# Two graph layers on eight cores: the masks of three query blocks transposed by DMA instead of by TensorE

## The chip, the cores and the metric

One Trainium2 chip, eight cores. Each core computes one of the eight batch elements with the same program and shares nothing with the others but the memory stacks. The time is the device time of the slowest core, in microseconds (us). The profiled times below are from the slowest core, core 7.

An engine name in a row is TensorE (PE, with PEld for its weight loads), VectorE (DVE), ScalarE (ACT), GpSimd (POOL) or SyncE (SP). A lower-case q behind a name means that engine's queue of instructions that issue DMAs.

## What is computed

Input `x` is 8 x 2048 x 256 in float32, `adj` is a symmetric 2048 x 2048 matrix of zeros and ones in int32. Two layers follow each other, each with a residual and a layer norm:

```
layer 0: q, k, v = x Wq', x Wk', x Wv' (+ biases), 4 heads of 64
         s = clip(q k' / 8, -10, 10);  s = -10 where adj == 0
         y = LN(softmax(s) v Wo' + bo + x) * gamma + beta
         x1 = LN(x + y)
layer 1: h = x1 W;  e = leaky_relu(s1[:, None] + s2[None, :]), masked by adj
         out = LN(x1 + softmax(e) h)
```

The mask `adj` is the same for all cores, all heads and both layers. The kernel doesn't rely on its symmetry.

## The kernel before

The queries are cut into 4 blocks of 512 (`NB`, `BLK`), each of 4 tiles of 128; the keys into 16 tiles of 128 (`MT`). Scores are kept transposed, keys on partitions and queries in columns, so the mask is needed with keys on partitions. It is held for the whole kernel in `limit`, 128 x 16 x 2048 in bfloat16: for key tile m and all queries, +CLIP where there is an edge and -CLIP where there is none. One VectorE instruction per key tile and head pair (`clip`, L868) clamps the scores from below and takes the minimum with `limit`.

**Layer 0 is `attend(n, first)`**, once for each query block n, written out by hand for each engine as 16 slots u = 0 to 15. In a slot two steps t = 2p and 2p + 1 are worked on (p = 16 n + u; a step is a key tile for one pair of heads):

- TensorE (L1431): `score` of the two steps, then `pv` of the steps of two slots earlier (`LAG` = 2), then odd work, among it `transpose_adj`.
- VectorE: `recip` and `scale` of the output of three slots earlier, then `clip` of the two steps.
- ScalarE (L678): odd work, among it `make_limit`, then `exps` of the two steps.
- GpSimd (L522): `rest` of a step (the low half of the probabilities, for 12 of 16 key tiles), `accumulate`, the loads of later masks, `rest` of the next step.

`probs` has 6 buffers (`SLOTS`), so the engines can be three slots apart. Each engine works in its written order; a waiting instruction holds all behind it.

**The masks' way.** GpSimd's queue loads mask rows with queries on partitions, from int32 to bfloat16. Block n's rows (n = 0 to 2) are parked in `limit`, in the columns of block n + 1: block n can only be put in place once block n - 1's rows, which lie there, are transposed. Block 3's rows come as eight halves of a tile through four small buffers (`small_stages`, loaded in `load_adj_half`, L431, the later ones by `load_more`, L514). A block is transposed in 8 units u, (tile t, half h) = (u % 4, u // 4) by `adj_part`; half h covers key tiles 8 h to 8 h + 7. `transpose_adj(n, u)` (L1269) is 8 TensorE transposes of 128 x 128 into the PSUM bank C, and `make_limit(n, u)` (L617) is one ScalarE activation of 128 x 1024 from that bank into `limit`, scale 2 CLIP and bias -CLIP. Units of block 0 run before and in the first slots of `attend(0)`. Units of block n + 1 run in `attend(n)`: the transposes in slots 5 to 11 and 14 of block 0 (`FIRST_ADJ`), in slots 0, 7 to 11, 14 and 15 of blocks 1 and 2 (`ADJ`), and `make_limit` one slot later. So `attend(3)` has no transposes and, but for the last unit of block 3 in slot 0, no `make_limit`. `clip(n, 0)` waits for the first four units of its block, `clip(n, 8)` for all eight.

**SyncE** issues the loads of x and the weights and then runs `batch()` (L373). There it waits for `wa_made`, two columns that VectorE makes for layer 1 in slot 8 of `attend(0)` (L827), because the scratch of that work lies in `xin`. Behind it come `load_residual(0)`, and in a loop over n `load_residual(n + 1)`, a wait for the layer norm of block n, and the store of that block's `x1` into `x1s`, which overlays Q.

**Layer 1** (`gat`) starts when `attend(3)` is over and reads `limit` as it is.

The wait that stands ahead of all later work of SyncE, and the mask's scaling:

```
sp.wait_ge(wa_made, 1)                                   # L381, SyncE, in batch()
load_residual(0)
...
act.wait_ge(adj_T, n * 2 * NT + u + 1)                   # L620, ScalarE, in make_limit(n, u)
```

Of the kernel before, what the change touches and what calls it, by code (L numbers as in the profile page):

```python
# [34 lines left out]
def adj_resnorm_kernel(nc, x, adj, Wq, bq, Wk, bk, Wv, bv, Wo, bo, gamma, beta, W1, a1, out):  # L35
# [36 lines left out]
    with ExitStack() as ctx:  # L72
# [3 lines left out]
        def sem(name):  # L76
            return ctx.enter_context(nc.semaphore(name))
# [103 lines left out]
        wa_made, w1_hi, w1_split, bias_made = sem("wa_made"), sem("w1_hi"), sem("w1_split"), sem("bias_made")  # L181
        adj_in = [sem(f"adj_in{n}") for n in range(NB - 1)] + [sem(f"adj_in3_{i}") for i in range(len(small_stages))]
        adj_T, lim_made = sem("adj_T"), sem("lim_made")
        x_in = [sem(f"x_in{n}") for n in range(NB)]
        x0_in = [sem(f"x0_in_half{h}") for h in range(2)]
        xT_psum, xT_hi, xT_split = sem("xT_psum"), sem("xT_hi"), sem("xT_split")
# [145 lines left out]


        SLOT = 2 * CH
        FIRST_ADJ = (5, 6, 7, 8, 9, 10, 11, 14)
        FIRST_LIMITS = {0: (2, 3), 1: (4,), 2: (5,), 3: (6,), 4: (7,)}
        ADJ = (0, 7, 8, 9, 10, 11, 14, 15)

        @block.sync
        def _(sp):  # L340
# [32 lines left out]
            def batch():  # L373

                sp.wait_ge(xT_psum, NB + AHEAD)
                sp.dma_start(w1f[:, :, 0:F], W1.rearrange("(t p) f -> p t f", p=P)).then_inc(w1_in, 16)
                for i in range(2):
                    sp.dma_start(abc[:, i, :], a1[i * F:(i + 1) * F, :].rearrange("f a -> a f").to_broadcast([P, F])).then_inc(w1_in, 16)  # L380
                sp.wait_ge(wa_made, 1)  # L381
                sp.wait_ge(xT_psum, NB + AHEAD)
                def load_residual(n):

                    sp.wait_ge(mix_read, n * 2)
                    sp.wait_ge(res_made, n * 2)
                    sp.dma_start(xres[:, :, :], x_v[n]).then_inc(res_in, 16)

                load_residual(0)
                for n in range(0, NB):  # L390
                    if n < NB - 1:
                        load_residual(n + 1)
                    sp.wait_ge(ln_done[1], (n + 1) * 2)
                    if n == NB - 3:
                        sp.wait_ge(adj_T, NB * 2 * NT)
# [12 lines left out]
        def _(pool):  # L408
# [197 lines left out]
        def _(act):  # L606
# [10 lines left out]
            def make_limit(n, u):  # L617

                t, h = adj_part(u)
                act.wait_ge(adj_T, n * 2 * NT + u + 1)  # L620
                if n == 0:
                    act.activation(limit[:, u * KT:(u + 1) * KT, 0:BLK], lim_tile(n, u).rearrange("p (m c) -> p m c", c=BLK),
                                   ACT.Identity, scale=2 * CLIP, bias=floor[:, 0:1]).then_inc(lim_made, 1)
                    return
                act.activation(limit[:, h * (MT // 2):(h + 1) * (MT // 2), n * BLK + t * P:n * BLK + (t + 1) * P],
                               lim_tile(n, u).rearrange("p (m c) -> p m c", c=P), ACT.Identity,
                               scale=2 * CLIP, bias=floor[:, 0:1]).then_inc(lim_made, 1)

            def qk_value(n, w):

# [46 lines left out]

            def attend(n, first):  # L678

                adj = FIRST_ADJ if first else ADJ  # L680
                for u in range(SLOT):
                    if first and u - 1 in FIRST_LIMITS:
                        for i in FIRST_LIMITS[u - 1]:
                            make_limit(0, i)
                    if first and u == 9:
                        w1_value()
                    if n > 1 and u == 0:
                        make_limit(n, 2 * NT - 1)
                    if n < NB - 1 and u - 1 in adj:
                        make_limit(n + 1, adj.index(u - 1))  # L690
                    if n > 1 and u < 2:
                        normalise(1, n - 2, u, x1t)
                    if n > 1 and u in (2, 3):
# [566 lines left out]
        def _(pe):  # L1260
# [7 lines left out]

            def transpose_adj(n, u):  # L1269

                t, h = adj_part(u)
                if n < NB - 1:
                    pe.wait_ge(adj_in[n], NT * 16)
                else:
                    pe.wait_ge(adj_in[NB - 1 + u % 4], 16 * (u // 4 + 1))
                if n > 0:
                    pe.wait_ge(lim_made, n * 2 * NT + u)
                elif u >= 2:
                    pe.wait_ge(lim_made, u - 1 + (u > 5))
                if n == 1 and u == 2 * NT - 1:  # L1280
                    pe.wait_ge(cT_split, 1)
                if n > 1 and u == 0:
                    pe.wait_ge(cT_split, 2 * (n - 2) + 1)
                if n > 1 and u == 1:
                    pe.wait_ge(mix_read, 2 * (n - 1))
                if n > 1 and u == 6:
                    pe.wait_ge(cT_split, 2 * (n - 1) + 1)
                for m in range(MT // 2):
                    part = adj_stage(n, t, h * (MT // 2) + m) if n > 0 else adj_stage(n, m % NT, u * KT + m // NT)
# [91 lines left out]
            def mix_T(n, o):  # L1381

                g = n
                pe.wait_ge(summed, adds((n * 2 + o + 1) * CH) + AHEAD)
                if g == NB - 1 and o == 1:
                    pe.wait_ge(cT_split, g * 2 + 1)
                elif o == 1:
                    pe.wait_ge(x1T_split, 2 * g + AHEAD)
                    if g < NB - 2:
                        pe.wait_ge(lim_made, (g + 2) * 2 * NT + 1)  # L1390
                else:
                    if g > 0:
                        pe.wait_ge(mix_read, g * 2)
                    if g < NB - 1:
                        pe.wait_ge(lim_made, (g + 2) * 2 * NT - 1 - (g > 0))
# [17 lines left out]
            def x1T(n, h):  # L1413
# [3 lines left out]
                    pe.wait_ge(o_scaled, TB // 2)  # L1417
                if n < NB - 2:
                    pe.wait_ge(cT_split, (n + 1) * 2 + 1)
                    pe.wait_ge(lim_made, min((n + 3) * 2 * NT + 1, NB * 2 * NT))  # L1420
# [10 lines left out]
            def attend(n, first):  # L1431


                adj = FIRST_ADJ if first else ADJ
                for u in range(SLOT):
                    p = n * SLOT + u
                    score(n, 2 * u, no_wait=p == 0)
# [214 lines left out]
```

## Time and profile before

| | us |
|---|---|
| median of 3 runs | 490.71 (490.4 to 505.2) |
| the profiled execution's own time | 488.68 |
| its span, slowest core (first to last instruction) | 486.8 |
| spans of the eight cores | 484.4 to 486.8 |
| layer 0 blocks 0 to 3, from first clip to first clip | 68.7, 69.1, 70.0, about 66 |
| layer 1 with its lead-in | 322 to 487 |

The span is 1.9 us shorter than the execution's own time, which is 2.0 us below the median. Busy shares over the span are 91% for TensorE, 82% for VectorE, 72% for GpSimd and 65% for ScalarE. A share over the whole span mixes the start, the four blocks of `attend` and layer 1; the stretches by block in the rows below show each for itself. Times in the rows count from the span's start.

### The profile page before, as it was taken

What the parts mean: (1) busy time and instruction counts of PE and PEld (TensorE: products, weight loads), DVE (VectorE), ACT (ScalarE), POOL (GpSimd) and SP (SyncE); (2) the same over time, 40 slices, a digit from 0 to 9 for tenths busy, and PEclk for the clock granted to TensorE, in tenths of its full rate; (3) what the DMA queues carried; (4) which work ended last, traced back from release to release, by engine and by line L of the source; (5) the groups of instructions that cost most, each with busy time, mean ns of one, the idle gap of its engine ahead of it and who ended that gap; (6) DMA issues with size and microseconds to landing.
All of it is one profiled execution on the core that took longest, in us unless ns stands there. A gap on an engine that the chain in (4) does not pass through costs nothing.

```text
span 486.8 us, 12426 instructions; the slowest of 8 cores (484.4 to 486.8 us)
## 1 busy us (share of the span) xinstructions
PE 442.2 (91%) x5261; PEld 318.7 (65%) x5261; DVE 400.8 (82%) x712; ACT 317.8 (65%) x405; POOL 350.5 (72%) x300
## 2 busy tenths in 40 slices
PE   6998999999999989999989999889669999999992
PEld 3564766777776766777666767578336776676782
DVE  2446799999989898999899999988999898884734
ACT  2335867867648858658777647455347867869770
POOL 1243879889898899998899798888835555564661
PEclk9899999999999999999999999999999999999998
DMA  7998700851001024103111010001100000100102
GB/s 151 171 148 120 106 1 2 132 73 17 3 2 44 3 44 82 30 2 67 24 23 46 1 46 1 1 1 44 44 1 1 1 1 2 43 1 1 45 0 86
DMA packets 17254, 19.66 MB, mean 40 GB/s; under 512 B 1328, under 2 KB 15664, under 8 KB 17200
## 3 DMA queue, kind: packets, MB, share of 16 engines
q0 software_dynamic: 7488, 8.39, 12.6%
q1 hardware_dynamic: 9168, 9.97, 7.7%
q8 instruction: 41, 0.67, 0.5%
q10 hardware_dynamic: 544, 0.52, 0.4%
q14 instruction: 13, 0.11, 0.1%
HBM read 23.07 MB, written 2.10 MB: 52 GB/s over the span
## 4 chain that ended last, share of the span: by engine, by line
PE 47%; DVE 28%; ACT 10%; POOL 9%; issue 6%; POOLq 0%; ACTq 0%; DVEq 0%
PE R L1377 9%; PE S L1346 9%; DVE probs L876 9%; POOL prest L480 5%; PE S L1298 4%; PE R L1298 4%; DVE R L1060 4%; PE S L1500 3%; PE S L1501 3%; PE S L1502 3%; PE R L1373 3%; ACT probs L645 3%; DVE st L912 2%; DVE probs L1157 2%; PE R L1374 2%
## 5 line engine op out<-in xcount | busy, mean ns | idle before, releaser
L480 POOL TENSOR_TENSOR prest<-probs 128x1024 f16<-128x1024 f32 x96 | 182.6, 1916 | 37.8 <-ACT probs L645 37.5
L645 ACT ACTIVATE probs<-probs,lift 128x1024 f32<-128x1024 f32 x128 | 145.7, 1151 | 80.4 <-DVE probs L876 80.1
L876 DVE SCALAR_TENSOR_TENSOR probs<-S,limit 128x1024 f32<-128x1024 f32 x128 | 151.3, 1215 | 2.1 <-PE S L1346 1.9
L1346 PE MATMUL S<-Q,K 64*128 64x512 f16 x768 | 96.4, 378 | 10.1 <-DVE probs L876 8.8
L1373 PE MATMUL R<-V,probs 128*128 128x65 f16 x768 | 100.7, 194 | 4.1 <-DVE osb L903 1.6
L1373 PEld LDWEIGHTS R<-V,probs 128*128 128x128 bf16 x768 | 83.6, 113 | 29.9 <-issue 18.2
L1374 PE MATMUL R<-V,probs 128*128 128x64 f16 x768 | 100.6, 194 | 0.0
L1375 PE MATMUL R<-V,prest 128*128 128x65 f16 x768 | 99.4, 192 | 0.0
L1377 PE MATMUL R<-V,probs 128*128 128x65 f32 x512 | 89.7, 288 | 0.0
L1377 PEld LDWEIGHTS R<-V,probs 128*128 128x128 f32 x512 | 76.7, 190 | 0.0
L1375 PEld LDWEIGHTS R<-V,prest 128*128 128x128 f16 x768 | 72.4, 99 | 0.0
L251 POOL TENSOR_TENSOR prest<-probs 128x1024 f16<-128x1024 f32 x24 | 45.4, 1893 | 37.2 <-ACT probs L753 37.2
L1374 PEld LDWEIGHTS R<-V,probs 128*128 128x128 bf16 x768 | 72.0, 98 | 0.0
L1502 PE MATMUL S<-V,prest 128*128 128x257 f16 x256 | 69.5, 271 | 0.0
L1346 PEld LDWEIGHTS S<-Q,K 64*128 64x128 f16 x768 | 30.8, 94 | 51.6 <-DVE probs L876 17.3
L1500 PE MATMUL S<-V,probs 128*128 128x257 f16 x192 | 52.3, 272 | 1.2 <-DVE r L1119 1.2
L1501 PE MATMUL S<-V,probs 128*128 128x256 f16 x192 | 52.8, 275 | 0.0
L714 ACT ACTIVATE R<-K,s 128x512 f32<-128x512 f32 x64 | 43.0, 680 | 10.7 <-DVE probs L1157 10.6
L1060 DVE SCALAR_TENSOR_TENSOR R<-limit,s,R 128x512 f32<-128x512 bf16 x56 | 42.0, 751 | 1.4 <-ACT s L664 0.6
L1157 DVE SCALAR_TENSOR_TENSOR probs<-limit,R 128x512 f32<-128x512 bf16 x48 | 32.7, 683 | 11.7 <-PE R L1479 11.3
L753 ACT ACTIVATE probs<-probs,g_lift 128x1024 f32<-128x1024 f32 x24 | 27.6, 1150 | 11.8 <-DVE probs L1157 11.8
L474 POOL TENSOR_TENSOR ctxs<-ctxs,osb 128x512 f32<-128x512 f32 x24 | 31.0, 1291 | 2.5 <-DVE osb L908 2.5
(180 smaller groups left out, 777.5 us busy)
## 6 DMA issues: line engine op xcount, KB each, us to landing
limit<-adj POOLq DMA_DIRECT2D x12, 512.0 KB, 11.6
xin<-x SPq DMA_DIRECT2D x4, 512.0 KB, 3.9
Q<-x1t SPq DMA_DIRECT2D x4, 512.0 KB, 2.9
out<-x1t SPq DMA_DIRECT2D x3, 512.0 KB, 2.9
probs<-x SPq DMA_DIRECT2D x2, 512.0 KB, 14.9
Q<-adj POOLq DMA_DIRECT2D x4, 256.0 KB, 4.2
xin<-x SPq DMA_DIRECT2D x2, 256.0 KB, 4.6
x1t<-x SPq DMA_DIRECT2D x1, 512.0 KB, 12.4
```

Source lines behind the costliest of these rows:

```text
L480: pool.tensor_tensor(prest[:, t % SLOTS, :, :], probs[:, t % SLOTS, :, :], pbf[:, t % SLOTS, :, :], ALU.subtract).then_inc(pool_rest_made, 1)
L645: act.activation(probs[:, t % SLOTS, :, :], probs[:, t % SLOTS, :, :], ACT.Exp, scale=1.0 / SC, bias=lift[:, 0:1]).then_inc(exped, 1)
L876: dve.scalar_tensor_tensor(probs[:, t % SLOTS, :, :], S[:, t % 2, :, :], -CLIP, limit[:, tile(t), blk(n)].unsqueeze(1).to_broadcast([P, 2, ...
L1060: dve.scalar_tensor_tensor(r, limit[:, m, blk(n)], s12[:, m, 1:2], r, ALU.min, ALU.max).then_inc(run_step, 1)
L1346: last = pe.matmul(S[:, t % 2, e, :], lhsT=K[rows_e, kk, o, m * P:(m + 1) * P], rhs=Q[rows_e, n, qk * FT + o, :], start=(kk, qk) == passes ...
L1373: pe.matmul(o, lhsT=hi, rhs=Vp[:, m, 0, h, :], start=i == 0, stop=False)
L1374: pe.matmul(o[:, 0:DH], lhsT=hi, rhs=Vp[:, m, 1, h, 0:DH], start=False, stop=False)
L1375: last = pe.matmul(o, lhsT=rest, rhs=Vp[:, m, 0, h, :], start=False, stop=i == KT - 1)
L1377: last = pe.matmul(o, lhsT=probs[:, slot, e, cols], rhs=V[:, m, h * DV:(h + 1) * DV], start=i == 0, stop=i == KT - 1)
L1500: pe.matmul(acc[:, 0:F + 1], lhsT=hi, rhs=Vg[:, m, 0, 0:F + 1], start=first, stop=False)
L1501: pe.matmul(acc[:, 1:F + 1], lhsT=hi, rhs=Vg[:, m, 1, 1:F + 1], start=False, stop=False)
L1502: last = pe.matmul(acc[:, 0:F + 1], lhsT=lo, rhs=Vg[:, m, 0, 0:F + 1], start=False, stop=end)
```

## The change

The masks of blocks 1 to 3 no longer pass through TensorE and PSUM. SyncE issues DMA transposes from SBUF to SBUF that put the zeros and ones, transposed, at their place in `limit`; ScalarE then scales them there in place. Block 0 is done as before.

- `turn(n)`, n = 1, 2: 16 DMA transposes of 128 x 512 (128 KB each), first the 8 of half 0 (semaphore `turned[n][0]`), then the 8 of half 1. `turn(1)` waits for all of block 0's TensorE transposes, `turn(2)` for all of `turn(1)` (`all_turned`).
- `turn_half(u)`: block 3, one DMA transpose of 128 x 1024 (256 KB) for each of the eight units.
- In SyncE's order `turn(1)`, `all_turned(1)` and `turn(2)` stand behind `wa_made` and `load_residual(0)`; the halves of block 3 stand between the residual loads and the stores of `x1`.
- `make_limit(n, u)`, n > 0, waits for all 8 DMAs of its half (block 3: for its one DMA), and stands in slots 8, 9, 11, 12, 13, 14, 15 and in slot 0 of its own block (`LIMITS`), in `attend(0)` too.
- `load_more` waits for the DMA transpose of the unit whose buffer it reuses. TensorE's waits that kept PSUM bank C apart for masks and the output projection go.

```diff
-        FIRST_ADJ = (5, 6, 7, 8, 9, 10, 11, 14)
+        LIMITS = (8, 9, 11, 12, 13, 14, 15)
-        ADJ = (0, 7, 8, 9, 10, 11, 14, 15)
...
                 sp.wait_ge(wa_made, 1)
                 sp.wait_ge(xT_psum, NB + AHEAD)
+                def turn(n):
+                    sp.wait_ge(adj_in[n], NT * 16)
+                    for h in range(2):
+                        for t in range(NT):
+                            for c in (2 * h, 2 * h + 1):
+                                sp.dma_start_transpose(
+                                    limit[:, c * NT:(c + 1) * NT, n * BLK + t * P:n * BLK + (t + 1) * P],
+                                    limit[:, t * NT + c, (n + 1) * BLK:(n + 2) * BLK]).then_inc(turned[n][h], 16)
+                def turn_half(u):
+                    t, h = adj_part(u)
+                    sp.wait_ge(adj_in[NB - 1 + u % 4], 16 * (u // 4 + 1))
+                    sp.dma_start_transpose(
+                        limit[:, h * (MT // 2):(h + 1) * (MT // 2), (NB - 1) * BLK + t * P:(NB - 1) * BLK + (t + 1) * P],
+                        small_stages[u % len(small_stages)]).then_inc(turned3[u], 16)
+                def all_turned(n):
+                    for h in range(2):
+                        sp.wait_ge(turned[n][h], 2 * NT * 16)
...
                 load_residual(0)
+                sp.wait_ge(adj_T, 2 * NT)
+                turn(1)
+                all_turned(1)
+                turn(2)
                 for n in range(0, NB):
+                    if n == 1:
+                        for u in (2, 3, 4):
+                            turn_half(u)
                     if n < NB - 1:
                         load_residual(n + 1)
+                    if n == 0:
+                        all_turned(2)
+                        for u in (0, 1):
+                            turn_half(u)
+                    if n == 1:
+                        for u in (5, 6, 7):
+                            turn_half(u)
                     sp.wait_ge(ln_done[1], (n + 1) * 2)
...
-                pool.wait_ge(adj_T, (NB - 1) * 2 * NT + u - 3)
+                pool.wait_ge(turned3[u - 4], 16)
...
             def make_limit(n, u):
-                act.wait_ge(adj_T, n * 2 * NT + u + 1)
...
+                if n < NB - 1:
+                    act.wait_ge(turned[n][h], 2 * NT * 16)
+                else:
+                    act.wait_ge(turned3[u], 16)
+                part = limit[:, h * (MT // 2):(h + 1) * (MT // 2), n * BLK + t * P:n * BLK + (t + 1) * P]
+                act.activation(part, part, ACT.Identity, scale=2 * CLIP, bias=floor[:, 0:1]).then_inc(lim_made, 1)
...
-                    if n > 1 and u == 0:
+                    if n > 0 and u == 0:
                         make_limit(n, 2 * NT - 1)
-                    if n < NB - 1 and u - 1 in adj:
-                        make_limit(n + 1, adj.index(u - 1))
+                    if n < NB - 1 and u in LIMITS:
+                        make_limit(n + 1, LIMITS.index(u))
...
-                    if n < NB - 1 and u in adj:
-                        transpose_adj(n + 1, adj.index(u))
```

## Rows read from the trace of the kernel before

**Rows 1.** Page part 1, whole span: busy us, share, instructions by engine.
```profile
PE 442.2 (91%) x5261; PEld 318.7 (65%) x5261; DVE 400.8 (82%) x712; ACT 317.8 (65%) x405; POOL 350.5 (72%) x300
```

**Rows 2.** Busy by stretch, blocks 2, 3: length, five engines, clock, DMA.
```profile
185.63:255.65 70.02, 66.87 (x1011) 49.08 (x1008) 64.56 (x105) 50.16 (x52) 63.52 (x45) 1.00 0.23 40
255.65:322.00 66.35, 61.20 (x893) 44.10 (x889) 62.07 (x97) 40.94 (x43) 57.61 (x36) 1.00 0.05 18
```

**Rows 3.** Block 2's stretch, identity transposes alone: PE, PEld, DVE, POOL.
```profile
185.63:255.65 70.02, 4.87 (x64) 3.94 (x64) 0.00 (x0) 0.00 (x0) 1.00 0.23 40
```

**Rows 4.** Timeline (start, duration): clips, slots 10, 11, 15, blocks 2, 3.
```profile
228.53 2.35 DVE L876 SCALAR_TENSOR_TENSOR probs<-S,limit 128x1024 f32<-128x1024 f32 x2
232.35 2.36 DVE L876 SCALAR_TENSOR_TENSOR probs<-S,limit 128x1024 f32<-128x1024 f32 x2 [0.27 <-PE S L1346]
250.67 2.35 DVE L876 SCALAR_TENSOR_TENSOR probs<-S,limit 128x1024 f32<-128x1024 f32 x2
...
298.54 2.35 DVE L876 SCALAR_TENSOR_TENSOR probs<-S,limit 128x1024 f32<-128x1024 f32 x2
301.64 2.35 DVE L876 SCALAR_TENSOR_TENSOR probs<-S,limit 128x1024 f32<-128x1024 f32 x2
319.95 2.35 DVE L876 SCALAR_TENSOR_TENSOR probs<-S,limit 128x1024 f32<-128x1024 f32 x2
```

**Rows 5.** End chain (start, length), block 0: one transposes' unit.
```profile
90.74 0.45 PE R L1290 x8
```

**Rows 6.** Waits of SyncE's queue: total us, times, longest.
```profile
SPq L387 <- DVE x1t L827: 50.6, 1, 50.6
```

**Rows 7.** Timeline, SyncE and TensorE: the wait's end; block 0's last transposes.
```profile
88.24 0.38 SPq L387 DMA_DIRECT2D xin<-x  x1
...
66.59 0.61 PE L1290 MATMUL R<-identb,limit 128*128 128x128 bf16 x8 [0.76 <-ACT limit L622]
```

**Rows 8.** Timeline, ScalarE, block 0: slot 8's activation, exponentials of 8, 13.
```profile
83.50 1.10 ACT L625 ACTIVATE limit<-R,floor 128x1024 bf16<-128x1024 bf16 x1
...
85.92 2.28 ACT L645 ACTIVATE probs<-probs,lift 128x1024 f32<-128x1024 f32 x2 [1.33 <-DVE probs L876]
...
106.01 1.15 ACT L645 ACTIVATE probs<-probs,lift 128x1024 f32<-128x1024 f32 x1 [1.42 <-DVE probs L876]
```

**Rows 9.** DMA: packets, MB, share of 16 engines; issues, us to landing.
```profile
q1 hardware_dynamic: 9168, 9.97, 7.7%
...
xin<-x SPq DMA_DIRECT2D x4, 512.0 KB, 3.9
Q<-x1t SPq DMA_DIRECT2D x4, 512.0 KB, 2.9
Q<-adj POOLq DMA_DIRECT2D x4, 256.0 KB, 4.2
```

**Rows 10.** Timeline, TensorE: first matmul of slot 10's pv, block 0.
```profile
92.52 0.20 PE L1373 MATMUL R<-V,probs 128*128 128x65 f16 x1
```

**Rows 11.** By line: duration ns min/median/max, first and last start.
```profile
L480 POOL TENSOR_TENSOR prest<-probs x96: 1882/1893/2692, 50.3 to 323.0; 128x1024 f16<-128x1024 f32 x96
...
L429 POOL DMA_DIRECT2D limit<-adj x12: 740/769/1003, 16.9 to 105.0; - x12
```

**Rows 12.** TensorE near the start: a pause (timeline), the stretch behind it.
```profile
10.99 0.69 PE L1298 MATMUL S<-xTh,WTh 128*128 128x512 f16 x2 [2.06 <-DVE WTl L813]
...
13.00:16.00 3.00, 3.00 (x14) 1.55 (x13) 0.00 (x0) 0.46 (x1) 0.00 (x0) 0.70 0.95 293
```

**Rows 13.** Timeline, ScalarE, block 2: idle before exponentials, slots 13, 14.
```profile
243.79 1.15 ACT L645 ACTIVATE probs<-probs,lift 128x1024 f32<-128x1024 f32 x1 [2.44 <-DVE probs L876]
...
248.81 2.28 ACT L645 ACTIVATE probs<-probs,lift 128x1024 f32<-128x1024 f32 x2 [2.14 <-DVE probs L876]
```

**Rows 14.** Timeline, GpSimd, ScalarE: block 3's last load; the norm after it.
```profile
243.72 0.57 POOL L435 DMA_DIRECT2D Q<-adj  x1
...
255.76 0.60 ACT L675 ACTIVATE x1t<-r,nmr,rs 128x256 f32<-128x256 f32 x1 [0.56 <-DVE nmr L939]
```

More of the change, by code:

```diff
@@ L183, in adj_resnorm_kernel @@
         adj_T, lim_made = sem("adj_T"), sem("lim_made")
+        turned = {n: [sem(f"adj{n}_turned_half{h}") for h in range(2)] for n in range(1, NB - 1)}
+        turned3 = [sem(f"adj3_turned{u}") for u in range(2 * NT)]
         x_in = [sem(f"x_in{n}") for n in range(NB)]
@@ L389, in batch @@
                 load_residual(0)
+                sp.wait_ge(adj_T, 2 * NT)
+                turn(1)
+                all_turned(1)
+                turn(2)
                 for n in range(0, NB):
+                    if n == 1:
+                        for u in (2, 3, 4):
+                            turn_half(u)
                     if n < NB - 1:
                         load_residual(n + 1)
+                    if n == 0:
[5 more added lines that the diff above has]
+                            turn_half(u)
                     sp.wait_ge(ln_done[1], (n + 1) * 2)
                     if n == NB - 3:
-                        sp.wait_ge(adj_T, NB * 2 * NT)
+                        for u in (2, 3, 6, 7):
+                            sp.wait_ge(turned3[u], 16)
                     sp.dma_start(x1s[:, n, :, :], x1t[:, :, :]).then_inc(x1_saved, 16)
@@ L619, in make_limit @@
                 t, h = adj_part(u)
-                act.wait_ge(adj_T, n * 2 * NT + u + 1)
                 if n == 0:
+                    act.wait_ge(adj_T, u + 1)
                     act.activation(limit[:, u * KT:(u + 1) * KT, 0:BLK], lim_tile(n, u).rearrange("p (m c) -> p m c", c=BLK),
@@ L624, in make_limit @@
                     return
-                act.activation(limit[:, h * (MT // 2):(h + 1) * (MT // 2), n * BLK + t * P:n * BLK + (t + 1) * P],
-                               lim_tile(n, u).rearrange("p (m c) -> p m c", c=P), ACT.Identity,
-                               scale=2 * CLIP, bias=floor[:, 0:1]).then_inc(lim_made, 1)
+                if n < NB - 1:
[4 more added lines that the diff above has]
+                act.activation(part, part, ACT.Identity, scale=2 * CLIP, bias=floor[:, 0:1]).then_inc(lim_made, 1)
             def qk_value(n, w):
@@ L678, in attend @@
             def attend(n, first):
-                adj = FIRST_ADJ if first else ADJ
                 for u in range(SLOT):
@@ L1269, in transpose_adj @@
             def transpose_adj(n, u):
[L1271 to L1278, printed above, removed]
-                    pe.wait_ge(lim_made, u - 1 + (u > 5))
[L1280 to L1287, printed above, removed]
+                pe.wait_ge(adj_in[n], NT * 16)
+                if u >= 2:
+                    pe.wait_ge(lim_made, u - 1 + (u > 5))
                 for m in range(MT // 2):
-                    part = adj_stage(n, t, h * (MT // 2) + m) if n > 0 else adj_stage(n, m % NT, u * KT + m // NT)
+                    part = adj_stage(n, m % NT, u * KT + m // NT)
                     last = pe.transpose(lim_tile(n, u)[:, m * P:(m + 1) * P], part, identb[:, :])
@@ L1387, in mix_T @@
                 elif o == 1:
+                    pe.wait_ge(cT_split, g * 2 + 1)
                     pe.wait_ge(x1T_split, 2 * g + AHEAD)
-                    if g < NB - 2:
-                        pe.wait_ge(lim_made, (g + 2) * 2 * NT + 1)
-                else:
[L1392 to L1395, printed above, removed]
+                elif g > 0:
+                    pe.wait_ge(mix_read, g * 2)
+                else:
+                    pe.wait_ge(lim_made, 2 * NT)
                 for t in range(NT):
@@ L1419, in x1T @@
                     pe.wait_ge(cT_split, (n + 1) * 2 + 1)
-                    pe.wait_ge(lim_made, min((n + 3) * 2 * NT + 1, NB * 2 * NT))
                     pe.wait_ge(x1T_split, 2 * n + h + AHEAD)
@@ L1431, in attend @@
             def attend(n, first):
-                adj = FIRST_ADJ if first else ADJ
                 for u in range(SLOT):
```

## Prediction, written before the result was known

> **What bounds the kernel now.** I read the busy shares first. TensorE is busy 91% of the span and VectorE 82% [rows 1], which makes the transposes on TensorE look expensive. A share over the whole span can't price them, so the stretches by block come next. In block 2 TensorE is busy 66.9 of 70.0 us, VectorE 64.6 and GpSimd 63.5 [rows 2]: three engines near their limit, in a pipeline three slots deep. Only 4.87 us of TensorE's time there are transposes, 64 of them [rows 3].
>
> The trace holds an experiment on just this. Block 3 has no transposes and all but no mask activations, and otherwise the work of block 2. Its first clip is where its stretch begins. From there to the clip of slot 10 block 2 takes 228.53 - 185.63 = 42.90 us and block 3 298.54 - 255.65 = 42.89; slot 10 takes 3.82 against 3.10; from slot 11 to slot 15 it is 18.32 against 18.31 [rows 2, 4]. So all transposes and mask activations of a block cost 0.72 us, in one slot. The rest lies beside VectorE and GpSimd, though the chain that ended last shows units of transposes in block 0, of 0.45 us each [rows 5].
>
> **What the change removes.** 24 units of 8 TensorE transposes, 24 x 0.45 = 10.8 us of the engine. By the comparison of blocks at most 0.72 us a block is gained, 2.2 us for three. The activation of slot 10 moves away, but slot 11 keeps its own beside a layer norm. I take a third, 0.7 us, bounds 0 and 2.2; the 10.8 us are a rival.
>
> **What it adds on ScalarE.** The 24 activations stay, now from SBUF in place. One took 1.10 us from PSUM [rows 8]; the exponential of as many elements from SBUF takes 1.15 us [rows 13]. Those 0.05 us are hidden by ScalarE's idle time. The new places in slots 13 and 14 have 2.44 and 2.14 us of idle time ahead of the exponentials [rows 13], more than the 1.1 us they take; without that cover each would cost about 1.1 us a block. Slots 1 and 10 lose theirs.
>
> **Where SyncE stands.** `turn(1)` needs block 0's TensorE transposes, done at about 67 us [rows 7]. But it stands behind `wa_made`: SyncE waits 50.6 us for VectorE's L827 [rows 6] and issues `load_residual(0)` at 88.24 us [rows 7]. No DMA transpose can start before 88.6 us. ScalarE's in-order place for the first mask activation of block 1 is slot 8, where the old one ran at 83.50 and the exponentials had to start at 85.92 [rows 8]. **ScalarE will stand there until all 8 DMAs of half 0 have landed.** Behind it wait the exponentials of slot 8, then `rest` on GpSimd, then `pv` of slot 10 on TensorE, then `recip` on VectorE. There is no deadlock: `wa_made` needs only clips whose `probs` buffers are free.
>
> **The price of one DMA transpose, d.** No row shows one; the bounds come from the nearest rows [rows 9]. Below: one issue on SyncE's queue, 0.38 us [rows 7]. Above: a whole SBUF-to-SBUF store of 512 KB from issue to landing, 2.9 us, with nothing overlapped. Between them, SyncE's queue took 7.7% of 16 x 486.8 us, 600 us of DMA engine time, for 9.97 MB in 9168 packets, 65 ns each. By bytes 128 KB are 7.9 us over 16 engines, 0.49 us; if each of its 512 rows of 256 bytes costs a packet, 512 x 65 ns / 16 = 2.1 us. I take the middle by ratio, 1.0 us: the move is of the same kind, but its pieces are a quarter of those of the row.
>
> The Trainium skill ("DMA: Bandwidth & Descriptors", Latency and other measured facts) gives 261 GB/s for a DMA transpose with a non-contiguous middle dimension. By that, d would be 0.50 us and the sum 4 us lower, an estimate that no row here can confirm.
>
> **The sum.** The residual load ahead in the queue lands 3.9 us after its issue [rows 9], at 92.1. Half 0 is turned at T = 92.1 + 8 x 1.0 = 100.1. Then come in series an activation (1.1), an exponential (1.15) and a `rest` (1.89) [rows 8, 11, 13], and `pv` of slot 10 starts at about 104.2 instead of 92.52 [rows 10]: 11.7 us late. The pair after it needs two `rest` more, which GpSimd, late itself, runs one behind the other at 1.89 us each; I add 1.0 us, half of one. TensorE then stood idle for over 10 us; after a pause of 2.06 us its granted clock fell to 0.70 between 13 and 16 us, part of it at 1.2 instead of 2.4 GHz [rows 12]. I add 0.5 us for a slow restart (bounds 0 and 2), as it runs mostly beside GpSimd's backlog. Less 0.7: **12.5 us**. The shift stays, since every slot is full and nothing later waits for an outside event that would absorb it.
>
> The profiled execution took 488.68 us, 2.0 below the median; 488.68 + 12.5 = 501.2, against the median 490.71 + 12.5 = 503.2. I forecast 503 us, 2.5% slower.
>
> **What I cost at nothing.** Half 1 of `turn(1)`: turned at 108.1, while its place in slot 13 (exponential at 106.01 [rows 8], 1.1 earlier for the activation) moves to about 117.4; it would stall from d = 2.2 on. `turn(2)` waits for the last rows of block 2, issued at 105.0 [rows 11], shifted to 117.5 and landed by an estimated 126 (256 KB land in 4.2 us [rows 9], these are 512). Its half 0 is due in slot 8 of block 1, over 60 us after slot 8 of block 0, so at 158 or later: hidden up to d = 3.6. Block 3: its last load is issued at 243.72, lands 4.2 us later, and a 256 KB transpose (2 d and 3 us of landing) is through at 253; the activation must start by 254.66, 1.1 ahead of the norm at 255.76 [rows 9, 14], both shifted alike. From d = 1.8 it would cost its excess, at most 3 us. On GpSimd's queue `load_more` waits for transposes that SyncE issued several slots before. SyncE's residual loads and stores move behind transposes by a few us, and their readers come tens of us later.
>
> **Rivals.**
> 1. *The transposes are cheap.* Place and mechanism as above, but d is below the point at which the whole falls under 2% (9.8 us): 2.7 us less, so d = 0.66. At 0.49 us it gives 503.2 - 4.1 = 499 us, not slower by the 2% bound. For it speaks that the data moves from SBUF to SBUF in large runs; against it the 256-byte rows. At d = 0.38 it is 498.
> 2. *The transposes run one after the other*, 2.9 us each: T = 88.6 + 23.2 = 111.8, half 1 at 135.0. The first stall is 24.2 us; slot 13's activation is then due at 129.1 and waits 5.9 us more: 30.1, 521 us. Against it: issues on this queue in the trace overlap their landings. The Trainium skill ("VectorE: DVE Perf Modes", The three transpose paths) counts 1309 ns for a DMA transpose of 128 x 128 against 390 ns on TensorE, and by it each DMA would take 5.2 us and the kernel some 558 us, an estimate from that page. The trace has TensorE's price lower still, 0.45 us for eight on the chain [rows 5].
> 3. *TensorE is the bound*, and all 10.8 us come back: 503.2 + 0.7 - 10.8 = 493 us. For it the 91%; against it the equal slots of blocks 2 and 3 [rows 4].
>
> **Chances and range.** Forecast (d from 0.66 to 2.1, 500.5 to 512 us) 0.52; cheap transposes 0.28; one by one 0.14; TensorE the bound 0.06. The range leaves out rival 3 and the half of rival 2 beyond 521: 494 to 521. Bounds for faster and slower are 2%, about what this kernel's measurement can tell. Slower: 0.52 + 0.14 = 0.66. Within 2%: 0.28, and rival 3's 0.06, of which 0.02 may pass to faster: 0.32. Faster: 0.02.
>
> **What would show it.** In the changed profile ScalarE waits at its in-place activation of slot 8, about 84 to 100 us, the largest single wait on a DMA in layer 0; the first transpose is issued just after 88.6; from slot 10 of block 0 on `pv` comes 11 to 13 us later than at 92.52, and the shift is the same at the start of layer 1. Slots of blocks 1 to 3 keep their lengths to 0.7 us. It would be wrong if half 0 landed before 97 us, if blocks 1 and 2 got shorter by several us each, or if a second wait on a DMA stood in slot 13 or at a later block.

## The result and the profile of the changed kernel

The changed kernel takes 503.91 us, the median of runs from 503.53 to 504.55, against 490.55 us before on the same chip: a ratio of 1.029, 95% interval 1.0276 to 1.0305. It is 13.4 us slower. (One of the four executions before, of 505.2 us, was a slow one, as happens now and then, and the ratio leaves it out.) The profiled execution took 504.55 us, its span 502.6.

First the busy shares of the whole span (page part 1: busy us, share, instructions):

```profile
PE 439.9 (88%) x5052; PEld 313.2 (62%) x5069; DVE 401.1 (80%) x712; ACT 318.0 (63%) x405; POOL 349.3 (69%) x300
```

TensorE lost 24 x 8 = 192 transposes and only 2.3 us of busy time [rows 1]; a stretch of its other work now runs at the lower clock, as the windows below show (without the stall, in the first experiment, it is busy for 434.0 us). The other engines are busy as long as before to 1.2 us, in a span 15.8 us longer. The added time is idle time, and the view for that is the list of waits (who waited for whom: us in total, times, longest), of SyncE's queue first, then of the engines:

```profile
SPq L412 <- DVE x1t L869: 50.6, 1, 50.6
```

```profile
POOL prest L520 <- ACT probs L688: 54.6, 30, 16.0
...
ACT limit L670 <- DMA limit<-limit: 16.9, 1, 16.9
...
PE R L1401 <- issue: 12.6, 1, 12.6
```

SyncE's wait is the one of [rows 6] to the tenth. The row of `limit` is new: ScalarE's mask activation waited for the transposes, in one of its 24 executions, 16.9 us. GpSimd's longest wait for ScalarE is 16.0 us, and TensorE was idle for 12.6. The chain that ended last shows how these hang together (start, length, what):

```profile
87.46 1.20 DVE x1t L869 x2
...
88.67 0.38 SPq L412
...
89.15 1.35 SPq L391
...
90.55 1.26 SPq L391
...
97.10 1.27 SPq L391
...
98.41 2.48 DMA limit<-limit
...
100.92 1.15 ACT limit L670
102.07 2.09 ACT probs L688 x2
104.16 1.02 issue
105.18 0.21 PE R L1401
```

VectorE's work makes `wa_made` true, SyncE issues the residual load, and 0.48 us after that load's start the first transpose. The transposes follow one behind the other on the queue: seven steps from 89.15 to 98.41, 1.32 us each, and the eighth lands 2.48 us after its issue began. Then ScalarE goes on, two exponentials follow, GpSimd's `rest` of the first runs from 103.18 to 105.07 (the chain has its end as "issue"), and `pv` of slot 10 starts at 105.18, not at 92.52 [rows 10]. While this stood, SyncE's queue was issuing and in the end no compute engine worked: the stretch from 96 to 100 us holds nothing at all on five engines (length, busy PE, PEld, DVE, ACT, POOL, granted clock, DMA share, GB/s; the later lines follow the restart):

```profile
92.00:96.00 4.00, 0.62 (x6) 0.10 (x2) 3.54 (x4) 0.00 (x0) 0.00 (x0) 1.00 0.96 167
96.00:100.00 4.00, 0.00 (x0) 0.00 (x0) 0.00 (x0) 0.00 (x0) 0.00 (x0) 0.62 0.51 102
100.00:104.00 4.00, 0.00 (x0) 0.00 (x0) 0.00 (x0) 3.08 (x3) 0.82 (x1) 0.50 0.50 102
...
106.00:108.00 2.00, 2.00 (x19) 2.00 (x16) 0.00 (x0) 2.00 (x3) 1.16 (x1) 0.50 0.31 61
112.00:114.00 2.00, 2.00 (x23) 1.05 (x20) 1.95 (x2) 0.80 (x1) 2.00 (x2) 0.50 1.78 130
114.00:118.00 4.00, 4.00 (x72) 3.05 (x69) 3.20 (x6) 2.54 (x3) 3.95 (x3) 1.00 0.54 60
```

Two things stand in it. With transposes alone on the move the 16 DMA engines are busy half of the time (0.51, at 102 GB/s, which is 128 KB in 1.3 us): the queue's issuing sets the pace, not the data. And TensorE's clock falls while it is idle and is still 0.50, the level of 1.2 GHz, when it has been busy again for some 8 us. From 105.18 on the chain runs over TensorE, and 12 score matmuls take 2.68 us there and the next 12 of the same kind 1.40 us, after the clock is back:

```profile
110.50 2.68 PE S L1374 x12
...
115.13 1.40 PE S L1374 x12
```

Where the time stays is read from the clips that start the blocks, as in [rows 4] (timeline of VectorE; blocks 0 to 3, and between the first two the clips of slots 10 and 11 of block 0):

```profile
48.29 1.22 DVE L918 SCALAR_TENSOR_TENSOR probs<-S,limit 128x1024 f32<-128x1024 f32 x1
...
93.23 1.21 DVE L918 SCALAR_TENSOR_TENSOR probs<-S,limit 128x1024 f32<-128x1024 f32 x1
111.94 1.23 DVE L918 SCALAR_TENSOR_TENSOR probs<-S,limit 128x1024 f32<-128x1024 f32 x1 [0.46 <-PE S L1374]
132.10 1.22 DVE L918 SCALAR_TENSOR_TENSOR probs<-S,limit 128x1024 f32<-128x1024 f32 x1
200.74 1.22 DVE L918 SCALAR_TENSOR_TENSOR probs<-S,limit 128x1024 f32<-128x1024 f32 x1
270.26 1.21 DVE L918 SCALAR_TENSOR_TENSOR probs<-S,limit 128x1024 f32<-128x1024 f32 x1
```

Blocks 0, 1 and 2 last 83.81, 68.64 and 69.52 us; before it was 68.66, 69.12 and 70.01. Block 0 is 15.15 longer, and slot 10 alone (111.94 - 93.23 = 18.71, before 3.86) accounts for 14.85 of that on its own. Blocks 1 and 2 are shorter by 0.48 and 0.49. Slot by slot only slots 10 and 11 differ there: slot 10 takes 3.10 instead of 3.82, slot 11 takes 5.21 instead of 4.98, and the others agree to 0.02 us (clips of slots 10, 11 and 12 of block 2):

```profile
243.63 2.34 DVE L918 SCALAR_TENSOR_TENSOR probs<-S,limit 128x1024 f32<-128x1024 f32 x2
246.73 2.35 DVE L918 SCALAR_TENSOR_TENSOR probs<-S,limit 128x1024 f32<-128x1024 f32 x2
...
251.94 1.21 DVE L918 SCALAR_TENSOR_TENSOR probs<-S,limit 128x1024 f32<-128x1024 f32 x1
```

On the eight cores block 0 lasts 83.25 to 84.36 us. The sum of the three, 14.2, is 0.8 above the difference of the medians. The rest of the execution varies from core to core by more than that: the first clip starts between 45.4 and 48.4 us, and from block 3's first clip to the end it takes 231.0 to 231.2 us on most cores, and 232.3 to 232.9 on those whose granted clock fell to 0.50 for 3 to 7 us in layer 1. In the profiled executions that is one core of eight before and four of eight here. Why the clock falls there was not followed.

### The profile page after: what moved, and what is told of

The parts are those of the page before. It is cut to its first block, busy times and chain, and to the rows that moved or that the text cites. A ratio compares the mean times of both kernels' runs of the same rounds, so it can differ in the third digit from the quotient of the medians.

```text
span 502.6 us, 12041 instructions; the slowest of 8 cores (498.8 to 502.6 us)
## 1 busy us (share of the span) xinstructions
PE 439.9 (88%) x5052; PEld 313.2 (62%) x5069; DVE 401.1 (80%) x712; ACT 318.0 (63%) x405; POOL 349.3 (69%) x300
## 4 chain that ended last, share of the span: by engine, by line
PE 42%; DVE 32%; ACT 12%; issue 5%; POOL 3%; SPq 2%; DMA 2%; POOLq 0%; ACTq 0%; DVEq 0%
DVE probs L918 11%; PE R L1405 8%; PE S L1374 7%; PE S L1326 5%; ACT probs L688 4%; PE R L1326 4%; DVE R L1102 3%; PE S L1522 3%; PE S L1523 3%; DVE st L954 3%; PE S L1524 3%; PE R L1401 2%; DVE R L947 2%; DVE probs L1199 2%; PE R L1402 2%
## 5 line engine op out<-in xcount | busy, mean ns | idle before, releaser
L1401 PE MATMUL R<-V,probs 128*128 128x65 f16 x768 | 101.8, 195 | 18.5 <-issue 12.6
L1401 PEld LDWEIGHTS R<-V,probs 128*128 128x128 bf16 x768 | 84.5, 114 | 45.4 <-issue 23.0
L1374 PE MATMUL S<-Q,K 64*128 64x512 f16 x768 | 98.6, 382 | 14.2 <-DVE probs L918 13.0
L1403 PE MATMUL R<-V,prest 128*128 128x65 f16 x768 | 100.5, 193 | 0.0
L1405 PE MATMUL R<-V,probs 128*128 128x65 f32 x512 | 92.2, 292 | 0.0
L1405 PEld LDWEIGHTS R<-V,probs 128*128 128x128 f32 x512 | 78.6, 194 | 0.0
L1199 DVE SCALAR_TENSOR_TENSOR probs<-limit,R 128x512 f32<-128x512 bf16 x48 | 32.7, 682 | 11.7 <-PE R L1501 8.7
L670 ACT ACTIVATE limit<-limit,floor 128x1024 bf16<-128x1024 bf16 x24 | 27.3, 1136 | 16.9 <-DMA limit<-limit 16.9
```

Source lines behind the costliest of these rows:

```text
L1374: last = pe.matmul(S[:, t % 2, e, :], lhsT=K[rows_e, kk, o, m * P:(m + 1) * P], rhs=Q[rows_e, n, qk * FT + o, :], start=(kk, qk) == passes ...
L1401: pe.matmul(o, lhsT=hi, rhs=Vp[:, m, 0, h, :], start=i == 0, stop=False)
L1403: last = pe.matmul(o, lhsT=rest, rhs=Vp[:, m, 0, h, :], start=False, stop=i == KT - 1)
L1405: last = pe.matmul(o, lhsT=probs[:, slot, e, cols], rhs=V[:, m, h * DV:(h + 1) * DV], start=i == 0, stop=i == KT - 1)
```

## The experiments

All edits are to the changed kernel, but for the one that says otherwise; ratios are to the kernel before, timed on the same chip beside it. Where cores are compared, times count from each core's first clip, set at 48.0.

**Queue order undone.** `turn(1)` is issued ahead of the wait on `wa_made`; nothing else changes.

```diff
-                sp.wait_ge(wa_made, 1)
-                sp.wait_ge(xT_psum, NB + AHEAD)
...
-                load_residual(0)
                 sp.wait_ge(adj_T, 2 * NT)
                 turn(1)
+                sp.wait_ge(wa_made, 1)
+                sp.wait_ge(xT_psum, NB + AHEAD)
+                load_residual(0)
```

> Undoes one thing: SyncE issues the 16 transposes of block 1 before it waits for wa_made, so from about 67 us on instead of 89. Theory (the loss is ScalarE's wait in slot 8 for half 0, and that is late only because of its place behind wa_made): half 0 is turned at about 80 us, ahead of the 83.5 us at which ScalarE comes, no wait on a DMA in block 0, block 0 back to 68 to 69 us, and the kernel at 489.5 us (the before less twice 0.5 us that blocks 1 and 2 already gained). Rival 1 (the transposes cost by their traffic or by the in-place activation, wherever they stand): 495 us or more, with longer slots while they run. Rival 2 (TensorE is the bound and the stall hides its gain): about 481 us.

Measured: 488.8 us, ratio 0.9983 (0.9967 to 0.9999). Timeline of SyncE, then of ScalarE:

```profile
67.17 25.85 SPq L388 DMA_TRANSPOSE limit<-limit  x16
93.20 0.46 SPq L409 DMA_DIRECT2D xin<-x  x1
```

```profile
83.43 1.13 ACT L669 ACTIVATE limit<-limit,floor 128x1024 bf16<-128x1024 bf16 x1
```

The same 16 transposes start at 67.17, the activation has its place at 83.43 as in [rows 8] and no idle time ahead of it, and no wait on a DMA transpose is left in the profile. Most of them hold the queue for 1.27 us, as in the changed kernel, and single ones for 1.9 to 2.7, so that on the whole they are 1.6 us apart. The residual load, now 5.0 us later if counted from the first clip, holds nobody up. Blocks 0 to 2 last 67.82, 68.62 and 69.51: each is 0.5 to 0.84 shorter than before. So the whole loss comes from the place in SyncE's order, both rivals of the expectation fall, and what is left of the change is a gain of 1.8 us in three blocks. The ratio shows 0.8 of it; in this profiled execution the clock fell in layer 1 on seven cores of eight, against one before, and the stretch from block 3's first clip to the end lasted 232.1 to 233.0 us on those.

**Half of it undone.** Four of half 0's eight transposes go ahead of the wait, four stay behind it.

```diff
-                turn(1)
+                turn(1, range(0, 4))
+                sp.wait_ge(wa_made, 1)
+                sp.wait_ge(xT_psum, NB + AHEAD)
+                load_residual(0)
+                turn(1, range(4, 4 * NT))
```

> Four of half 0's eight transposes of block 1 are issued before the wait for wa_made, four behind it. Theory (time follows the moment at which half 0 is turned, one for one): half 0 at 89.2 + 4 x 1.3 + 1.2 = 95.6 us, 5.2 us earlier than in the changed kernel, so 498.7 us, or somewhat less if the shorter idle time of TensorE also shortens its slow restart. Rival (traffic or in-place work costs): 503 us or more, since nothing of that changes.

Measured: 498.94 us, ratio 1.0189 (1.0166 to 1.0212). Timeline of ScalarE:

```profile
95.26 1.15 ACT L672 ACTIVATE limit<-limit,floor 128x1024 bf16<-128x1024 bf16 x1 [11.55 <-DMA limit<-limit]
```

On the eight cores, counted from the first clip, the activation comes at 95.1 to 95.3 instead of 100.4 to 100.6: 5.3 us earlier for four transposes fewer behind the wait, 1.32 each. The total, 9.4 us over the kernel before, lies where the expectation put it.

**Twice as many, half as large.** Block 1's transposes are of 128 x 256 (64 KB): same bytes, twice the instructions.

```diff
+                                k = 2 if n == 1 else 1
+                                for i in range(k):
+                                    w = BLK // k
...
-                        sp.wait_ge(turned[n][h], 2 * NT * 16)
+                        sp.wait_ge(turned[n][h], (2 if n == 1 else 1) * 2 * NT * 16)
```

> The transposes of block 1 are cut into 128 x 256 (64 KB) each, twice as many DMAs for the same bytes; all else as in the changed kernel. Theory (a transpose costs SyncE's queue about 1.27 us whatever its size): half 0 turned at 89.2 + 16 x 1.25 + 1.3 = 110.5 us instead of 100.9, the kernel about 9.7 us slower than the changed one, 513.5 us. Rival (the bytes cost, the queue is paced by data): half 0 still at about 101 us, 504 us.

Measured: 525.86 us, ratio 1.0737 (1.0711 to 1.0763). The transposes (line: duration ns min/median/max, first and last start), and ScalarE's activations that waited:

```profile
L394 SPq DMA_TRANSPOSE limit<-limit x48: 1190/1252/2648, 88.3 to 159.1; - x48
```

```profile
110.07 1.15 ACT L675 ACTIVATE limit<-limit,floor 128x1024 bf16<-128x1024 bf16 x1 [26.87 <-DMA limit<-limit]
...
138.64 1.15 ACT L675 ACTIVATE limit<-limit,floor 128x1024 bf16<-128x1024 bf16 x1 [8.65 <-DMA limit<-limit]
```

Half 0 came at 110.07, where it was expected, but the total missed by 12.4 us. A second wait in slot 13, of 8.65 us on this core and 3.2 to 7.7 on the others, was left out of the expectation: half 1, also doubled, no longer fits between slots 8 and 13. Behind it the granted clock fell to 0.50 a second time (0.51 in the mean from 138 to 152 us), which is not priced here. A 64 KB transpose holds the queue as long as one of 128 KB (the row counts block 1's 32 of 64 KB and block 2's 16 of 128 KB together; the 32 alone have a median of 1.25 us). In the changed kernel two sizes stand beside each other too, the 256 KB ones of block 3 in the second row:

```profile
L391 SPq DMA_TRANSPOSE limit<-limit x32: 1190/1270/2681, 89.2 to 150.2; - x32
L399 SPq DMA_TRANSPOSE limit<-Q x4: 1231/1235/1334, 208.6 to 262.9; - x4
```

64, 128 and 256 KB: 1.25, 1.27 and 1.24 us. The cost is by instruction.

**Are TensorE's transposes worth anything?** In the kernel before, blocks 1 to 3 do one transpose of each unit's eight, and ScalarE's activation reads that one eight times, so that the masks of these blocks are not right.

```diff
-                 for m in range(MT // 2):
+                 for m in range(MT // 2 if n == 0 else 1):
```

> The kernel before, with one TensorE transpose instead of eight in each unit of blocks 1 to 3; ScalarE's activation reads that one eight times, so its length and all waits stay (the masks of these blocks then hold copies of one key tile). It takes about 24 x 0.4 = 9.5 us of work from TensorE and nothing else. Theory (that work lay beside VectorE, GpSimd and ScalarE): 489.5 to 490.5 us, 0 to 1 us less than before. Rival (TensorE is the bound): 481 us.

Measured: 487.9 us, ratio 0.9962 (0.9948 to 0.9975). 24 x 7 = 168 transposes fewer, seven eighths of the 10.8 us of the prediction and so 9.5 us, gave 1.9 us by the ratio and 2.4 by the blocks (67.35, 68.59, 69.47 us). That TensorE is the bound, which wanted 481, falls. The expectation of 0 to 1 us was too small by about one.

**The clock, first try.** 48 matmuls whose result nobody reads stand ahead of slot 10's `pv`, to keep TensorE busy during the stall.

```diff
+                    if first and u == 10:
+                        keep_busy(D, 48)
```

> In the changed kernel TensorE runs 48 matmuls of 512 columns into an unused PSUM bank while it waits for pv of slot 10 of block 0 (10.4 us at full clock, the wait is 12.6 us). Theory A (the low clock after the pause costs): granted clock stays at full, the first pair of pv takes 2.8 instead of 5.3 us, and the kernel gains 2 to 2.5 us, about 501.6 us. Theory B (the restart runs beside GpSimd's and ScalarE's backlog, as the 0.5 us of the forecast had it): within 0.5 us of the changed kernel, 503.4 us.

Measured: 505.39 us, ratio 1.0325 (1.0297 to 1.0353). The filler didn't keep the clock: the matmuls ended 2.8 to 3.7 us before `pv` could start (TensorE's idle time there), and around the start of `pv` the granted clock fell to 0.50 on all eight cores, for about 3 us on two of them and for 7 to 10 on six (windows of core 7, one of the six, then of core 0, one of the two; columns as above):

```profile
104.00:106.00 2.00, 0.00 (x0) 0.00 (x0) 0.19 (x1) 2.00 (x4) 1.71 (x1) 1.00 0.62 130
106.00:108.00 2.00, 1.71 (x19) 1.74 (x20) 0.74 (x1) 2.00 (x3) 0.96 (x3) 0.73 0.64 76
108.00:110.00 2.00, 2.00 (x17) 2.00 (x17) 0.00 (x0) 2.00 (x3) 2.00 (x2) 0.50 0.63 66
```

```profile
108.00:110.00 2.00, 2.00 (x15) 0.61 (x12) 1.54 (x2) 1.75 (x2) 2.00 (x2) 0.60 1.07 159
110.00:112.00 2.00, 2.00 (x54) 1.68 (x54) 1.67 (x4) 1.86 (x2) 2.00 (x2) 1.00 1.29 212
```

The two cores with the short loss had a block 0 of 82.03 and 82.08 us, the six others 83.7 to 84.9. Half 0 came 0.8 to 1.8 us later than in the changed kernel, on all cores. Its transposes were issued at the same times; the last took 3.3 to 4.3 us to land instead of 2.5, with no load of GpSimd's under way. Why is not settled. The total, 1.5 us above the changed kernel's, does not part the two theories.

**The clock, second try.** 62 matmuls in place of 48.

```diff
-                        keep_busy(D, 48)
+                        keep_busy(D, 62)
```

> As the run with 48 filling matmuls, with 62 (13.4 us), so that TensorE is busy up to the moment at which pv of slot 10 can start; with 48 it stood idle for 3.7 us before that and its granted clock fell to 0.50 behind the restart in six of eight cores. Theory A (the low clock costs about 2.5 us, as in the two cores that kept it, whose block 0 took 82.0 us): clock at full through block 0 in all cores, block 0 at 82 us or 1.7 us under the changed kernel, even though half 0 then landed 0.8 us later; 502 us. Theory B (no cost): block 0 stays at 83.7 to 84.5 us, 504 us.

The two cores that this takes as having kept the clock had lost it too, for about 3 us.

Measured: 503.19 us, ratio 1.0262 (1.0247 to 1.0278). Windows of one core:

```profile
104.00:106.00 2.00, 2.00 (x11) 0.90 (x10) 0.00 (x0) 2.00 (x4) 1.48 (x1) 1.00 0.38 79
106.00:108.00 2.00, 2.00 (x27) 1.60 (x25) 0.93 (x1) 2.00 (x3) 1.13 (x2) 1.00 0.60 125
```

The granted clock is 1.00 throughout block 0 on all cores, and from 106 to 108 TensorE does 27 matmuls where the changed kernel did 19. Block 0 lasts 81.70 to 82.26 us on all cores, 81.92 in the mean against 83.78, although half 0 again came about 1.0 us later (101.55 against 100.51 in the mean). If the later landing is carried on one to one, the slow clock costs 1.86 + 1.04 = 2.9 us. That it is carried on so, the cores show: block 0, less what half 0 came later than that mean of 100.51, lasts 80.9 us on all eight. In the same way the first try gives 81.2 on the two cores with 3 us of slow clock, 82.7 to 82.8 on the five with 7 and 83.9 on the one with 10, and the changed kernel, whose TensorE worked at 0.50 for 8 to 10 us behind its restart, 83.4 to 84.3. The longer the clock stayed low, the longer was block 0. Of the 1.86 us the two ratios to the kernel before show 1.4, the medians 0.7.

**ScalarE's places moved instead.** The transposes stay behind `wa_made`; in `attend(0)` the activations go from slots 8, 9, 11 to 15 to slots 12, 12, 13, 14, 14, 15, 15.

```diff
+        LATER = (12, 12, 13, 14, 14, 15, 15)
...
-                    if n < NB - 1 and u in LIMITS:
-                        make_limit(n + 1, LIMITS.index(u))
+                    for i, at in enumerate(LATER if first else LIMITS):
+                        if n < NB - 1 and u == at:
+                            make_limit(n + 1, i)
```

> SyncE's order stays as in the changed kernel; only ScalarE's places in block 0 move from slots 8, 9, 11 to 15 to slots 12, 12, 13, 14, 14, 15, 15. Theory (it is the place of the wait in ScalarE's order that costs): half 0 is turned at about 101 us as before, slot 12 begins about then, so the long wait is gone and what is left is ScalarE doing seven activations in four slots, 2 to 5 us: 492 to 494 us. Rival (the transposes cost by themselves, or their lateness on SyncE does): 500 us or more.

Measured: 502.43 us, ratio 1.026 (1.0239 to 1.0282). The expectation was missed by 8 to 10 us. Half 0 came at 106 to 109 instead of 100.5. The DMA issues from 89.5 to 110 us (size, median us to landing), then ScalarE's wait:

```profile
limit<-adj POOLq DMA_DIRECT2D x2, 512.0 KB, 8.2
...
limit<-limit SPq DMA_TRANSPOSE x13, 6.5
```

```profile
109.67 2.19 ACT L671 ACTIVATE limit<-limit,floor 128x1024 bf16<-128x1024 bf16 x2 [8.36 <-DMA limit<-limit]
```

In the changed kernel the stall of ScalarE also holds back GpSimd, and with it GpSimd's loads of block 2's rows; its next one is issued at 105.02, after half 0 has landed. Once ScalarE no longer stalls, the loads run beside the transposes, and these land after 6.5 us in the median instead of 2.5. They also follow each other more slowly, half 0's 1.7 to 1.95 us apart instead of 1.3. The expectation took 2.5 for a property of the transpose; it was one of the quiet queue. The changed kernel's own trace has both (issues from 92.5 to 104.9 us, then from 104.9 to 112, with the load of 105.02):

```profile
limit<-limit SPq DMA_TRANSPOSE x10, 2.5
```

```profile
limit<-adj POOLq DMA_DIRECT2D x1, 512.0 KB, 7.8
limit<-limit SPq DMA_TRANSPOSE x5, 7.1
```

Behind the wait the granted clock fell to 0.50 here too, for 14 to 17 us.

**The same with the loads out of the way.** GpSimd's loads of block 2's rows go to slots 12 to 15.

```diff
-                    if first and u in (7, 9, 11, 13):
-                        load_adj(NB - 2, ((u - 7) // 2,))
+                    if first and u in (12, 13, 14, 15):
+                        load_adj(NB - 2, (u - 12,))
```

> As the run with ScalarE's later places, and GpSimd's four loads of block 2's rows moved from slots 7, 9, 11, 13 of block 0 to slots 12 to 15, so that none runs beside the transposes of half 0. Theory (in that run half 0 landed at 106 to 109 us instead of 100.5 because GpSimd's loads, which the changed kernel's own stall held back, ran beside the transposes): half 0 is in at about 100.5 us, the wait in slot 12 is under 1 us, and the kernel is at 492 to 495 us. Rival (something else delays it, such as traffic of the engines on SBUF): half 0 stays at 106 us or later and the time near 502 us.

Measured: 499.49 us, ratio 1.0196 (1.0166 to 1.0226). The mechanism is there and the total missed. DMA issues from 89 to 102 us, from 102 to 125 us, and ScalarE's waits:

```profile
limit<-limit SPq DMA_TRANSPOSE x10, 2.9
```

```profile
limit<-adj POOLq DMA_DIRECT2D x3, 512.0 KB, 8.8
limit<-limit SPq DMA_TRANSPOSE x6, 8.1
```

```profile
100.57 2.19 ACT L671 ACTIVATE limit<-limit,floor 128x1024 bf16<-128x1024 bf16 x2 [1.99 <-DMA limit<-limit]
...
118.70 1.15 ACT L671 ACTIVATE limit<-limit,floor 128x1024 bf16<-128x1024 bf16 x1 [8.28 <-DMA limit<-limit]
```

With the queue quiet half 0 lands at 101.1 to 102.2 on all cores, after 2.9 us in the median. The displaced loads then meet half 1, whose transposes take 8.1 us to land, and the wait stands in slot 14, 4.6 to 8.3 us by core. The granted clock falls to 0.50 here too, for 7 to 14 us in blocks 0 and 1, and these two blocks together last 5.6 to 12.0 us longer than in the first experiment. Quick landings in a quiet stretch (2.5 and 2.9 us) and slow ones beside the loads (6.5 and 8.1) now stand in two kernels each. The expectation's rival, half 0 at 106 us or later, falls.

**A version that beats both.** The queue order of the first experiment, and in blocks 0 to 2 places of the activations moved to slots where ScalarE idles.

```diff
-        LIMITS = (8, 9, 11, 12, 13, 14, 15)
+        FIRST_AT = (8, 9, 10, 11, 12, 14, 15)
+        LIMITS = (5, 6, 7, 8, 13, 14, 15)
...
-                load_residual(0)
                 sp.wait_ge(adj_T, 2 * NT)
                 turn(1)
+                sp.wait_ge(wa_made, 1)
+                sp.wait_ge(xT_psum, NB + AHEAD)
+                load_residual(0)
```

> As the first experiment (block 1 turned before the wait for wa_made), and ScalarE's places moved: slots 8, 9, 10, 11, 12, 14, 15 in block 0, slots 5, 6, 7, 8, 13, 14, 15 in blocks 1 and 2, where ScalarE has idle time and no layer norm stands beside. Theory: slot 11 of blocks 1 and 2 falls from 5.21 to 4.98 us as in block 3, 0.5 us in all: 489.0 us, 0.3% under the kernel before. Rival (the places don't matter once the wait is gone): as the first experiment.

Measured: 487.98 us, ratio 0.9959 (0.9943 to 0.9975); blocks 0 to 2 last 67.34, 68.40 and 69.27. Slot 11 of blocks 1 and 2 takes 4.97 us, as expected, and so each of these blocks is 0.72 to 0.74 shorter than before; block 0 gains another 0.5 against the first experiment. It is 0.4% faster than the kernel before and 3.2% faster than the changed one, and about what leaving out seven of eight transposes on TensorE gave. That the new places help shows in the blocks; the ratios of this run and of the first experiment overlap in their intervals.

## Where the prediction held and where it did not

**Place and mechanism held.** SyncE behind `wa_made`, the first transpose right behind the residual load, ScalarE standing in slot 8 until half 0 is there, GpSimd and TensorE behind it: the chain and the waits have them in this order. With the queue order undone the loss goes to nothing; with half undone it goes to 9.4 us, with half 0 doubled it rises to 36.3.

**The arrival of half 0, T, came out near (100.1, measured 100.9) from two errors that cancel.** The sum had the transposes wait for the residual load's landing; they did not, the first was issued at 89.15. And d was taken as 1.0 us between bounds of 0.38 and 2.9; it is 1.32 from start to start. It is also not the kind of cost the middle was made from: [rows 9]'s bytes or packets per DMA engine play no part, since 64, 128 and 256 KB cost the same. A last landing of 2.48 us stood nowhere in the sum. As measured: 89.15 + 7 x 1.32 + 2.48 = 100.9. The term "landing of the load ahead, 3.9" had the size of what it should have been, a landing, at the wrong end. The Trainium skill ("DMA: Bandwidth & Descriptors", Latency and other measured facts) with its 261 GB/s would have d at 0.50, an estimate; the trace disagrees, at 102 GB/s, because in these rows the data was not what limited.

**Behind T** the step from ScalarE's restart to `pv` was 1.1 + 1.15 + 1.89 = 4.14; it took 105.18 - 100.92 = 4.26. `pv` is 12.66 us late in this execution, 0.44 of it from a later first clip: 12.2, forecast 11.7.

**The slow restart was mis-sized**: 0.5 us with bounds 0 and 2, measured 2.9, outside the bounds. The price was read from a pause of 2.06 us at the kernel's start [rows 12]; the idle time here was 12.6 us, and the clock stayed at 1.2 GHz until about 114 us. "Mostly beside GpSimd's backlog" is the part that failed: the chain then runs over TensorE, which set the pace itself. The backlog of GpSimd, forecast as 1.0, is left with 15.15 - 12.2 - 2.9 + 0.84 = 0.9 by difference; it was not measured by itself.

**The gain was mis-sized too**: 0.7 us for three blocks, measured 0.84 + 0.48 + 0.49 = 1.8, within its bound of 2.2. In blocks 1 and 2 slot 10 gave back its whole 0.72, as the comparison of blocks 2 and 3 had it, and slot 11 grew by 0.23; with other places for the activations (the last experiment) the 0.72 remain. Together 12.2 + 2.9 + 0.9 - 1.8 = 14.2 in the blocks against a forecast of 12.5, 13.4 by the medians. That 503 came within 1 us of 503.9 is luck in part: a restart of nearly six times its price was met by a larger gain, and the medians differ by 0.8 less than the blocks, which is not explained.

**The shift did not stay the same**, though the prediction had that among its signs: `pv` of slot 10 is 12.2 us late, block 1's first clip 15.15 and block 3's 14.2, since the slow clock costs its time behind that `pv`, and the gains of blocks 1 and 2 come later still.

**Costed at nothing, and nothing:** half 1, `turn(2)`, block 3, the in-place activations. One wait in 24 is the evidence. Half 1 has little to spare (on the eight cores it is in at 114.6 to 115.7 us and needed at 119.3 to 120.5): doubled, it cost waits of 3.2 to 8.65 us. That fits the point of d = 2.2 that the prediction gave for it, though the two runs do not fix the point.

**Not in the prediction at all:** that the landing of a transpose depends on GpSimd's loads. In the changed kernel the stall itself kept them away. It decided both experiments that left the queue's order and moved ScalarE's places.

**The rivals.** *Cheap transposes* falls with d = 1.32, twice its point of 0.66. *One by one* at 2.9 us falls: on the queue they do go one by one, but each for its issue alone, and the landings overlap. The Trainium skill ("VectorE: DVE Perf Modes", The three transpose paths) gave 1309 ns for 128 x 128; the trace has 1.27 us of queue for 128 x 512, so the estimate that multiplied it by four, to 5.2 us, does not agree with the trace. *TensorE the bound* falls with the run that leaves out 168 transposes for about 2 us.

## What to carry to other kernels

Before moving work to a DMA queue, find what stands ahead of it in that queue's order and what its consumer stands in front of in its own: both are in-order, and here a wait of 50 us on the one became 17 us on the other while the data had been ready since 67 us. Price many small DMAs by the instruction first (count x issue, plus one landing) and only then by bytes, and ask which other queue will be running beside them when the stall is gone. A share of 91% on an engine is not a price; two blocks of the same trace, one with the work and one without, are.

## What the runs showed of the hardware that was not expected

- A DMA transpose from SBUF to SBUF holds SyncE's queue for 1.2 to 1.3 us in the median, whether it moves 64, 128 or 256 KB; single ones took up to 3.7 (first experiment). An ordinary load's issue there took 0.38.
- It lands 2.5 us after its issue (2.9 in one run) when it runs alone, and 6.5 to 8.1 us after it beside GpSimd's 512 KB loads, which themselves take 7.8 to 8.8 (three kernels).
- TensorE's granted clock averaged 0.62 from 96 to 100 us, within an idle time that began at 92.6; it was 0.50 at the restart at 105.2 and until about 114, though TensorE had a matmul under way all the time from 106. That cost 2.9 us on top of an idle time of 12.6.
- An activation of 128 x 1024 bf16 in place in SBUF took 1.14 us, from PSUM 1.10 [rows 8].
- In both runs with filler matmuls on TensorE half 0 landed later, by 0.8 to 1.8 us, though it was issued at the same times. Why is not settled.
